# A recurrence step: o times 2^-13 and minus o by two VectorE instructions in place of one

**Profile.** One profiled execution on the slowest core, in us unless ns is written; L12 is line 12 of the kernel. 1 busy time (PEld: TensorE's weight loads), 2 busy tenths in 40 slices (PEclk: granted clock), 3 DMA queues, 4 the chain that ended last, 5 costly groups with the idle time before them and its releaser, 6 DMA issues.

```text
span 2864.1 us, 80371 instructions
## 1 busy us (share of the span) xinstructions
PE 2377.1 (83%) x27014; PEld 1223.0 (43%) x27014; DVE 1742.3 (61%) x13013; ACT 1452.3 (51%) x8454; POOL 31.3 (1%) x34
## 2 busy tenths in 40 slices
PE   4989878888888888888888888888888888888887
PEld 4764465434344443443334434344444443434443
DVE  6457787555555555555555555555555555555555
ACT  5432135555555555555555555555555555555554
POOL 0000031000000000000000000000000000000000
PEclk9999989999999999999999999999999999999999
DMA  7010000000000000000000000000000000000000
GB/s 259 1 38 0 0 1 7 2 2 2 2 2 2 2 2 2 2 2 2 2 2 2 2 2 2 2 2 2 2 2 2 2 2 2 2 2 2 2 2 16
DMA packets 12883, 27.68 MB, mean 10 GB/s; under 512 B 1972, under 2 KB 9655, under 8 KB 10423
## 3 DMA queue, kind: packets, MB, share of 16 engines
q1 hardware_dynamic: 10406, 22.02, 2.2%
q10 hardware_dynamic: 2064, 0.55, 0.1%
HBM read 21.52 MB, written 1.05 MB: 8 GB/s over the span
## 4 chain that ended last, share of the span: by engine, by line
ACT 42%; PE 30%; DVE 17%; issue 10%; DMA 1%; SPq 0%; DVEq 0%; ACTq 0%
ACT work L635 25%; PE psum L469 15%; DVE work L939 13%; ACT work L626 11%; ACT psum L628 5%; PE psum L384 4%; PE psum L471 3%; PE psum L328 3%; PE psum L440 2%; PE psum L341 1%; DVE work L860 1%; DMA work<-in_adj_dram 1%; DVE FT L898 1%; PE psum L448 1%; PE psum L364 1%
## 5 line engine op out<-in xcount | busy, mean ns | idle before, releaser
L440 PE MATMUL psum<-MASKT,identity_b 128*128 128x448 bf16 x6076 | 1477.5, 350 | 0.0
L469 PEld LDWEIGHTS psum<-work,MASK 128*128 128x128 f16 x12288 | 543.9, 96 | 1235.6 <-DVE work L939 1234.6
L469 PE MATMUL psum<-work,MASK 128*128 128x1 f16 x12288 | 722.1, 166 | 394.8 <-DVE work L939 392.1
L626 ACT ACTIVATE work<-psum 128x1 f32<-128x1 f32 x2048 | 350.8, 171 | 1102.5 <-PE psum L471 1102.5
L635 ACT ACTIVATE work<-psum,work 128x3 f32<-128x3 f32 x2048 | 726.5, 355 | 8.6 <-DVE work L947 5.7
L934 DVE TENSOR_TENSOR work<-work 128x2 f32<-128x2 f32 x2048 | 329.1, 161 | 572.6 <-ACT work L630 572.6
L471 PE MATMUL psum<-work,MASK 128*128 128x1 f16 x6144 | 642.8, 163 | 0.0
L939 DVE CUSTOM_DVE_ANT_0 work<-work 128x5 f16<-128x5 f32 x2048 | 344.3, 168 | 311.7 <-ACT work L635 26.2
L440 PEld LDWEIGHTS psum<-MASKT,identity_b 128*128 128x128 bf16 x6076 | 436.1, 95 | 183.4
L471 PEld LDWEIGHTS psum<-work,MASK 128*128 128x128 f16 x6144 | 505.1, 96 | 0.0
L944 DVE SCALAR_TENSOR_TENSOR work<-psum,work 128x1 f32<-128x1 f32 x2048 | 432.7, 211 | 3.7 <-issue 3.7
(11 more groups left out here) (135 smaller groups left out, 1030.3 us busy)
## 6 DMA issues: line engine op xcount, KB each, us to landing
work<-in_adj_dram SPq DMA_DIRECT2D x16, 1024.0 KB, 5.0
work<-in_L_ffn_Wd_dram SPq DMA_DIRECT2D x4, 512.0 KB, 6.2
out_dram<-work SPq DMA_DIRECT2D x4, 256.0 KB, 2.3
work<-in_L_ffn_bd_dram SPq DMA_DIRECT2D x1, 512.0 KB, 6.4
W<-in_L_ffn_W_dram ACTq DMA_DIRECT2D x1, 256.0 KB, 2.8
watt<-in_L_gnn_w_att_dram ACTq DMA_DIRECT2D x2, 64.0 KB, 5.6
work<-in_L_gnn_Wq_dram SPq DMA_DIRECT2D x1, 64.0 KB, 8.2
Wfc<-in_L_gnn_W_fc_dram ACTq DMA_DIRECT2D x1, 64.0 KB, 5.9
```

What stands on the lines that cost most here:

```text
L440: nc.tensor.matmul(bank(b)[:, HALF:CH], identity_b[:], MASKT[:, part % NGATE, 0:CH - HALF], start=False, stop=False, skip_group_check=True)
L469: nc.tensor.matmul(into, Vparts[:, gate, part, :], h_high[:, q, 0:1], start=False, stop=False, skip_group_check=True)
L626: nc.scalar.activation(sig_i[:, q], bank(NGATE * k)[:, col:col + 1], ACT.Sigmoid, scale=1.0 / SCALE_G).then_inc(i_ready, 1)
```

**Timings so far.**

| | before |
|---|---|
| time, median of 3 runs | 2867.71 us (2866.27 to 2871.64) |
| profiled execution: own time | 2865.86 us |
| profiled execution: span | 2864.1 us |
| PE busy | 2377.1 us (83%) |
| ACT busy | 1452.3 us (51%) |
| DVE busy | 1742.3 us (61%), 13013 instructions |
| granted TensorE clock, mean | 0.99 of full speed |

**Task.**

```python
def step(carry, xs):
    h, c = carry
    xi_t, xf_t, xg_t, xo_t = xs
    i_t = jax.nn.sigmoid(xi_t + h @ V_i)
    g_t = jnp.tanh(xg_t + h @ V_c)
    o_t = jax.nn.sigmoid(xo_t + h @ V_o)
    c_new = h * c + i_t * g_t
    h_new = o_t * jnp.tanh(c_new)
    return ((h_new, c_new), h_new)
```

**Change tried.** The one `tensor_tensor` with a broadcast o and a two-element tile of factors becomes two `tensor_scalar` with the factor as a constant, each adding 1 to `o_scaled`; L939 waits for both. The tile of factors goes, and the setup ahead of the loop is rearranged, with six memsets as before.

```diff
-        factors = region(SMALL + 8, 2)
...
-            for part, value in ((TZ[:, :, 1:4:2], ROUND_H), (OZ[:, :, 1:2], -1.0), (OZ[:, :, 3:4], 1.0),
-                                (factors[:, 0:1], SCALE_H), (factors[:, 1:2], -1.0), (h_high[:, 0, 0:1], 0.0)):
+            for part, value in ((TZ[:, :, 1:2], ROUND_H), (TZ[:, :, 3:4], ROUND_H), (OZ[:, :, 1:2], -1.0), (OZ[:, :, 3:4], 1.0),
+                                (h_high[:, 0, 0:1], 0.0), (h_high[:, 1, 0:1], 0.0)):
                 chain.step(v.memset(part, value))
...
                 dve.wait_ge(o_ready, t + 1)
-                v.tensor_tensor(oz[:, 0:3:2], oz[:, 4:5].to_broadcast([P, 2]), factors, ALU.mult).then_inc(o_scaled, 1)
+                v.tensor_scalar(oz[:, 0:1], oz[:, 4:5], SCALE_H, None, ALU.mult).then_inc(o_scaled, 1)
+                v.tensor_scalar(oz[:, 2:3], oz[:, 4:5], -1.0, None, ALU.mult).then_inc(o_scaled, 1)
 
                 dve.wait_ge(tanh_ready, t + 1)
-                dve.wait_ge(o_scaled, t + 1)
+                dve.wait_ge(o_scaled, 2 * t + 2)
```

**Outcome.** The edit cost 3.2% of the run time.

| | before | after |
|---|---|---|
| time, median | 2866.99 us (4 runs, 2864.96 to 2871.64) | 2958.35 us (4 runs, 2956.27 to 2963.32) |
| ratio to before | | 1.032, 95% interval 1.0306 to 1.0334 |
| profiled execution: own time | 2865.86 us | 2956.27 us |
| profiled execution: span | 2864.1 us | 2954.5 us |
| median start of L939 to the next | 1155 ns | 1208 ns |

The kernel became 3.2% slower, 91 us. (In the kernel after, lines of TensorE and ScalarE stand one lower: its L634 is tanh(c), L468 and L470 the gate products. L933 and L934 are the two new instructions; L939 to L947 kept their numbers.)

A forecast was written before the change was run, and what follows sets the result against it. The bound was a once-a-step chain through TensorE's gate products, ScalarE's sigmoid and tanhs, and VectorE's L939. The change added 0 us a step to it, so no measurable change: 2868 us, range 2863 to 2882 us.

The forecast's parts named there:

- Where the instruction on o stood on the chain: L934 in the recurrence: no share in the chain, in tanh(c)'s shadow, its result ready 0.11 us before tanh's.
- The spacing of the two instructions: VectorE's pair on o: starts 0.07 us apart, the second at 1501.04, ending at 1501.20, before tanh's end.
- The slack: At L939: o's last result 0.04 us ahead of tanh's end, both reaching it in 0.04 us, so tanh ends last.
- The strongest way to the other side: At L939: starts 0.13 us apart put the second result 0.02 us after tanh's, about 2909 us; slower by over 0.2%: 0.22.
- The sum: Whole recurrence: 0 us a step on the chain; added busy time, about 0.3 ms over 2048 steps, falls into idle time.

**Why the prediction was wrong.**

The prediction said "no change", because the second instruction on o would end before tanh(c) and so be hidden. The kernel went from 2867 to 2958 us. The main cause: VectorE's product of `tz` and `oz` (L939) needs two results, and its wait on o is a separate instruction of VectorE's sequencer; L939 starts 105 ns behind the start of that wait. Over o this path had already been the last to end in the kernel before, by some 4 ns, so the 0.05 us by which the change delays o's last part went onto nearly every one of 2048 steps. With the separate wait taken away (o's parts and tanh add to one semaphore) the changed kernel took 2841.4 us, 117 us less, and its two instructions cost nothing.

**Where the instruction on o stood on the chain.** The prediction took from the chain of waits that the instruction on o (L934 before) had no share in it and ran in tanh's shadow. That was wrong. The chain names as releaser what ended last, tanh, and enters the rest as "issue"; in the kernel before that rest was an unsuspicious 0.03 us. From the end of sigmoid(o) the two paths of the kernel before add up as follows, in typical values of the 2048 steps. Over o: 31 ns to the start of its instruction, 161 ns of it, 39 ns to the wait, 105 ns to L939, together 336 ns. Over tanh: its end 300 ns after, and 31 to 32 ns that L939 needs where it has one wait only, together about 332 ns. With the separate wait taken away from the kernel before as well, the median step went from 1155 to 1151 ns.

**The spacing of the two instructions.** Right: 0.07 us, and the second ended ahead of tanh, as forecast. The second was even shorter than forecast, 143 ns on average where the one instruction of before took 161.

**The slack.** This is the step that failed. The prediction held that a result of VectorE's own reaches the next waiting instruction in 0.04 us, read from c's instruction to the product of h and c, and so left a slack of 0.04 us. That product has one wait. L939 has two, and there the 0.04 us (39 ns) lead only to the sequencer's wait, with 105 ns more behind it. The prediction had the path over o 0.11 us ahead of tanh's before the change and 0.04 us ahead after it. By the paths above it was some 4 ns behind before the change, and about 58 ns behind after it (33 ns to the start of the first instruction, 71 to the second, 143 of it, 38 to the wait and 105 to L939, 390 ns in all, against 332). The difference, 54 ns, is 71 ns of spacing and 2 ns of a later first start, less the 18 ns by which the second instruction is shorter and 1 ns less to the wait; the median step grew by 53 ns, from 1155 to 1208.

The Trainium skill, "Perfetto Trace Analysis", section "Sequencer-only Instruction (DRAIN, etc)", states that the record of such an instruction starts only once its semaphores are satisfied, and that the sequencer fetches and decodes the next instruction only after it is done. The traces agree: the record is 21 ns long and starts 38 or 39 ns after o's last part, and L939 starts 84 or 85 ns after its end; with the two waits in the other order the distance was the same.

**The strongest way to the other side.** It had the right direction and place, the second result too late for L939, but asked for a spacing of 0.13 us to give 2909 us. The spacing stayed at 0.07, and what made it late were the 105 ns behind the separate wait. With the two waits in the other order, so that the separate one was on tanh, L939 came 141 ns behind tanh and the changed kernel took 3064.8 us in its one run.

**The sum.** 53 ns in 2047 steps are 108 us, but the profiled span grew by 90. The difference is in long steps. Before, 80 steps were over 60 ns longer than the median and cost 21.8 us together; after, 16 were, and cost 2.8, so 19 us were given back. (108 less 19 is 89; the rest is 1.2 us in the first L939's start, 471.6 for 470.3 us, and rounding.) In one of the 64 that went, VectorE's timeline of the kernel before reads:

```profile
2005.15 0.17 DVE L939 CUSTOM_DVE_ANT_0 work<-work 128x5 f16<-128x5 f32 x1
2005.24 0.09 DVE L939 DVE_READ_ACCUMULATOR2_ANT work<- 128x1 f16 x1
2005.58 0.16 DVE L941 TENSOR_TENSOR work<-work 128x1 f32<-128x1 f32 x1 [0.26 <-issue]
2005.66 0.21 DVE L944 SCALAR_TENSOR_TENSOR work<-psum,work 128x1 f32<-128x1 f32 x1
2005.91 0.16 DVE L947 TENSOR_TENSOR work<-work 128x1 f32<-128x1 f32 x1
2006.00 0.16 DVE L934 TENSOR_TENSOR work<-work 128x2 f32<-128x2 f32 x1
2006.55 0.17 DVE L939 CUSTOM_DVE_ANT_0 work<-work 128x5 f16<-128x5 f32 x1 [0.39 <-ACT work L635]
```

L941 waits for nothing and starts 0.34 us after the record ahead of it, not together with it; tanh(c) is then late, since it needs L947. An extra instruction that nothing waited for, put into the kernel before, left the median step at 1156 ns and had 16 long steps: that kernel took 2855.0 us, 13 less than before. The same 16 steps are left in the two kernels in which L939 has one wait, which is why these were faster than their 4 ns a step explain: 4 ns in 2047 steps are 8 us, the long steps some 18, and they measured 26 us (two instructions on o) and 29 us (one) under the kernel before.

What the 64 further long steps of the kernel before are is open. Long steps come there in a fixed pattern of five in every 128. One of the five is the one that all kernels share; in it ScalarE's tanh(c) starts 340 ns or more behind its sequencer's wait where it usually takes 110. In the other four it is a VectorE instruction that starts late, and it always stands a multiple of 128 records behind the L934 of the first step: 128, 256, 640 and 768, and the same again every 896 records, which are 128 steps of seven. That looks like the supply of instructions in code without a loop, but it is only argued. It is not the count alone: the kernel before and the one with one wait and two instructions on o both have seven VectorE records a step, and only the former has these delays.

**What to carry to other kernels.**

In these kernels an instruction that waits for two semaphores has one wait, the one written last, as an instruction of the sequencer in front of it. Count that path to the instruction's start with the sequencer's part (here the product came 141 ns behind tanh's end where the separate wait was on tanh, and 31 to 32 ns where it carried its only wait), and look for the record of the wait, which a timeline of engine work leaves out. The 105 ns are VectorE's: ScalarE's tanh(c) also has two waits, and in the 32 steps of the kernel before in which its separate one clearly came last it started 63 or 64 ns behind that wait's start. Let results that are needed together add to one semaphore, if nothing can count it up early; if two waits must stay, the separate one should be on the result that comes first, since here the other order cost 106 us. And an "issue" gap in the chain of waits, however short, means that what is named ahead of it may not be what released it.

**What the runs showed of the hardware.**

- From the start of VectorE's separate wait to the start of the instruction behind it: 105 or 106 ns in 1982 to 2048 of the 2048 steps of the four kernels that have it, 21 of them the record of the wait, whether it waited for VectorE's result or ScalarE's.
- On ScalarE the record of such a wait is 17 ns, and the instruction behind it started as little as 63 ns after the wait's start.
- A result of VectorE's own shows at a waiting VectorE instruction 38 or 39 ns after its end; one of ScalarE's starts the VectorE instruction that carries the wait 31 to 33 ns after its end.
- With nothing waited for that the traces show, an instruction can start late and make its step 0.17 to 0.37 us longer, in a pattern that repeats every 128 steps. In the kernel before these are 80 steps; one more instruction in a step, or the separate wait taken away, left 16 of them and saved about 18 us of 2867. The cause is open.
